# Expert results kept in queue order and gathered per node, against results scattered to the nodes; three epochs of tiles against four

## The chip, the cores and the metric

One of the eight cores of a Trainium2 chip runs the kernel. The metric is device time in microseconds (us) for one execution. TensorE (PE) does the matrix products, VectorE (DVE) elementwise work, ScalarE (ACT) activations and copies out of PSUM, GpSimd (POOL) issues indirect DMAs, and SyncE (SP) issues most of the plain DMAs. All data is float32.

## The reference

12500 nodes with 256 features, 212500 edges sorted by target. A graph layer is followed by a mixture of experts in which each node takes the two best of eight experts:

```python
msgs = features[edge_src] * edge_weight[:, None]         # features = layernorm(x)
agg  = segment_sum(msgs, edge_dst, num_segments=12500)
x    = x + einsum('ni,oi->no', agg, W) + b
xf   = layernorm(x)
probs = softmax(xf @ gate_w + gate_b)                    # 8 experts
top2_vals, top2_idx = top_k(probs, 2)
out  = sum over the two experts e of a node:
         probs[e] * (gelu(xf @ w1[e] + b1[e]) @ w2[e] + b2[e])
x    = x + out
```

## The kernel before

**Groups and turns.** The edges are cut into 208 groups of 1024. A plan (`plan`, line 149) is made when the program is built: a list of turns, and every engine walks through the same list in its own program order. Turns 0 to 207 are "busy": in turn t POOL issues the eight indirect DMAs (128 rows of 256 features each) that gather the source rows of group t (`gather`, line 447), PE multiplies the rows of group t-1 by a mask of weights to sum them (`sums`, line 776, 16 matmuls of line 783), and DVE adds the sums of group t-2 into `acc`. POOL may run up to three groups ahead, as there are `R = 3` buffers `rows`: `gather(t)` waits for the sums of group t-3. Turns from 208 on are the tail, without groups.

**Tiles and parts.** A tile is 128 nodes, 98 in all. Once the sums of a tile are whole, it goes through `linear` (graph matmul), `node` (layer norm, DVE), `gate` (logits). Some tiles together (2 to 8) are a part: `softmax`, `choose`, `place` run once for a part on DVE and give each choice its row in the queue of its expert. PE then sorts each tile's rows by expert (`sort`), ACT stores the sorted tile in a DRAM buffer `stage`, and SP copies the run of each expert to the queues in DRAM, `slots` (`copy_runs`, line 552: eight copies a tile, line 568, with addresses from registers).

**Items.** A block of 128 rows of one expert's queue is an item. An item is loaded by SP (rows `xi` and the 512 KB of `w1`; lines 592 and 595), turned by PE (line 847), multiplied up (line 860), put through gelu by ACT (line 1054), multiplied down (line 876), and finished by DVE in `result` (line 1435). The plan lets one or two items take a step in a busy turn, and two or three in a tail turn. At the end of an epoch (some parts together) the open blocks are filled with blank rows, so that each epoch has whole items: four epochs of 30, 32, 22 and 14 tiles give 67 + 71 + 51 + 35 = 224 items.

**Results.** Each row of an item carries the number of its node. `result` reads it into `result_i`, and POOL scatters the 128 finished rows of the item to their nodes in a DRAM tensor `results` with an indirect DMA (`scatter_result`, line 475, line 477 in the profile), in its program order two turns later in the busy turns and one turn later in the tail. When all items of an epoch are there, SP loads for one tile a turn the two result rows of each node (`got`) and the node's own row (`res`), `load_results`, line 597; DVE adds the three (`add_results`), SP stores the tile. What is left in the tail goes in batches of four tiles (`load_batch`, line 609). The tiles of the last epoch, the late ones, come after everything else (`finish_late`, line 643). There are four buffers `y_sb` for finished items: `result(i)` waits until the scatter of item i-4 has landed.

## Time and profile before

| what | value |
|---|---|
| median of 3 runs | 2654.87 us (2648.48 to 2655.98) |
| profiled execution, its own time | 2653.09 us |
| its span, first to last instruction | 2651.2 us |
| PE busy | 2118.5 us, 80% |
| POOL busy | 1819.5 us, 69% |
| DVE busy | 1464.6 us, 55% |
| ACT busy | 664.3 us, 25% |
| mean granted TensorE clock | 0.898 of full |
| turn 24 begins (POOL's first gather of group 24) | 278.60 us |
| turn 157 begins | 1771.52 us |
| turn 207 begins | 2372.68 us |
| last sums of PE end, about | 2399 us |

A busy share is an average over stages. An engine's busy time doesn't count the time between two DMAs that it issues, in which it prepares the next: for POOL, idle time put down to "issue" is work too. A line "idle before <-X" tells what ended the waits of a group of instructions, with the total of each.

### The profile page before, as it was taken

To read this page: it belongs to the slowest core of one execution; us is meant where nothing else is said; L and a number is where in the kernel's file an instruction comes from. 1 tells how busy PE (TensorE), PEld (TensorE's weight loads), DVE (VectorE), ACT (ScalarE), POOL (GpSimd) and SP (SyncE) were. 2 spreads that over 40 slices of the span, in tenths; PEclk is the share of its full clock that TensorE was granted. 3 is DMA by queue.
4 is the path that set the end of the run, shared out by engine and by line. 5 is a ranking of instruction groups with operands and counts; after the bars stand their busy time and mean duration, and the time that the engine had idled before them with its cause. 6 is when DMAs were issued, how large, how long until landed. Compare 5 with 4: busy or idle time off the path is not lost.

```text
span 2651.2 us, 47128 instructions
## 1 busy us (share of the span) xinstructions
PE 2118.5 (80%) x11356; PEld 1664.7 (63%) x11357; DVE 1464.6 (55%) x6118; ACT 664.3 (25%) x1932; POOL 1819.5 (69%) x1905
## 2 busy tenths in 40 slices
PE   4666776698689699987788789799898887996595
PEld 3444454476477577765566566577777766775485
DVE  7888454465365364464466375364556565574243
ACT  2332121122122123222122122123232222322232
POOL 7666777777777777777777777777777776770021
PEclk8767898899899899998889899899999988998798
DMA  8766846867758768858879868869788887985596
GB/s 290 242 199 213 250 141 190 262 205 240 238 187 256 251 205 283 287 175 275 279 223 315 269 210 273 257 190 319 256 259 284 286 281 248 322 267 165 168 369 220
DMA packets 304874, 652.64 MB, mean 246 GB/s; under 512 B 61364, under 2 KB 196182, under 8 KB 291926
## 3 DMA queue, kind: packets, MB, share of 16 engines
q1 hardware_dynamic: 171812, 356.59, 40.0%
q0 software_dynamic: 90624, 247.58, 30.7%
q10 hardware_dynamic: 42162, 45.37, 4.9%
q8 instruction: 102, 1.67, 0.3%
q14 instruction: 174, 1.43, 0.2%
HBM read 548.25 MB, written 210.23 MB: 286 GB/s over the span
## 4 chain that ended last, share of the span: by engine, by line
PE 27%; POOL 24%; DVE 14%; issue 13%; DMA 11%; SPq 9%; DVEq 1%; ACT 1%; ACTq 0%; POOLq 0%
POOL rows L450 22%; PE bank L783 9%; PE bank L876 8%; SPq L568 6%; PE bank L860 6%; DMA slots<-stage 5%; POOL results L477 2%; DMA results<-y_sb,result_i 2%; DVE spread L1237 2%; DMA rows<-xhat,src_t 1%; DVE bn L1216 1%; DMA xi<-slots 1%; DMA stage<-sorted_x 1%; PE bank L803 1%; PE bank L811 1%
## 5 line engine op out<-in xcount | busy, mean ns | idle before, releaser
L450 POOL DMA_INDIRECT rows<-xhat,src_t x1488 | 1425.9, 958 | 468.4 <-issue 448.5
L783 PE MATMUL bank<-rows,spread 128*80 128x256 f32 x3328 | 890.1, 428 | 222.7 <-DMA rows<-xhat,src_t 151.2
L783 PEld LDWEIGHTS bank<-rows,spread 128*80 128x80 f32 x3328 | 557.7, 171 | 517.5 <-issue 187.6
L876 PE MATMUL bank<-w,hT 128*128 x1792 | 457.5, 401 | 53.0 <-DVE y_sb L1448 33.0
L860 PEld LDWEIGHTS bank<-xiT,w 128*128 128x128 f32 x3584 | 442.8, 195 | 32.5 <-DMA w<-in_w 8.7
L860 PE MATMUL bank<-xiT,w 128*128 128x128 f32 x3584 | 446.8, 279 | 12.2 <-DMA w<-in_w 7.0
L876 PEld LDWEIGHTS bank<-w,hT 128*128 128x128 f32 x1792 | 339.5, 200 | 111.2 <-issue 69.5
L1250 DVE TENSOR_TENSOR acc<-acc,bank 128x160 f32 x208 | 66.9, 322 | 616.8 <-PE bank L773 557.0
L1054 ACT ACTIVATE hT<-bank,b1T 128x128 f32<-128x128 f32 x896 | 255.8, 368 | 597.2 <-PE bank L860 523.7
L477 POOL DMA_INDIRECT results<-y_sb,result_i x224 | 222.6, 994 | 259.7 <-DVE y_sb L1448 206.4
L1237 DVE TENSOR_SCALAR spread<-iota_w,dst_rel,wgt 128x80 f32<-128x80 f32 x1488 | 365.2, 339 | 0.1
L1443 DVE CAST result_i<-xi 128x1 int32 x224 | 34.4, 153 | 392.8 <-PE bank L876 298.2
L450 POOL DMA_INDIRECT rows<-in_x,src_t x176 | 168.3, 956 | 78.6 <-issue 51.0
L1002 ACT ACTIVATE sums_n<-bank 80x256 f32<-80x256 f32 x186 | 69.8, 375 | 492.3 <-PE bank L783 492.1
L847 PE MATMUL bank<-ident,xi 128*128 128x128 f32 x448 | 89.2, 282 | 77.7 <-DMA xi<-slots 77.6
L1008 ACT ACTIVATE xs<-x_t,shift,rstd 128x256 f32<-128x256 f32 x98 | 59.1, 603 | 347.5 <-DVE shift L1287 338.2
L811 PE MATMUL bank<-xs,sort_mask 128*128 128x272 f32 x392 | 130.3, 415 | 17.0 <-DVE sort_mask L1391 12.1
L1015 ACT ACTIVATE sorted_x<-bank 128x272 f32<-128x272 f32 x196 | 77.4, 395 | 203.8 <-PE bank L811 187.9
L773 PE MATMUL bank<-ident,sums_n 80*128 80x80 f32 x416 | 68.8, 247 | 66.2 <-ACT sums_n L1000 46.4
L1042 ACT ACTIVATE xiT<-bank 128x256 f32<-128x256 f32 x224 | 88.9, 397 | 119.6 <-PE bank L847 118.0
L803 PE MATMUL bank<-gnn_wT,acc 128*128 128x256 f32 x392 | 106.9, 396 | 10.8 <-DVE acc L1250 10.6
L847 PEld LDWEIGHTS bank<-ident,xi 128*128 128x128 f32 x448 | 57.5, 144 | 89.4 <-DMA xi<-slots 82.9
(175 smaller groups left out, 1694.7 us busy)
## 6 DMA issues: line engine op xcount, KB each, us to landing
w<-in_w SPq DMA_DIRECT2D x224, 512.0 KB
slots<-stage SPq DMA_DIRECT2D x784, 136.0 KB
xi<-slots SPq DMA_DIRECT2D x224, 136.0 KB, 4.7
stage<-sorted_x ACTq DMA_DIRECT2D x98, 272.0 KB
rows<-xhat,src_t POOLq DMA_INDIRECT x1488
got<-results SPq DMA_DIRECT2D x73, 256.0 KB, 5.6
x_t<-in_x SPq DMA_DIRECT2D x97, 128.0 KB
x_d<-x_t ACTq DMA_DIRECT2D x97, 128.0 KB
```

The costliest lines, as they stand in the source:

```text
L450: pool.indirect_dma_start(rows[q][:, c, :], None, x if g < RAW else xhat, bass.IndirectOffsetOnAxis(ap=src_t[:, g * CG + c:g * CG + c + 1] ...
L477: pool.indirect_dma_start(results, bass.IndirectOffsetOnAxis(ap=result_i[i % YB][:], axis=0), y_sb[i % YB][:], None).then_inc(y_out[i % YB ...
L568: sp.dma_start(slots[bass.ds(b, P), :], stages[t % STAGES][bass.ds(a, P), :]).then_inc(runs_in, 16)
L783: done = nc.tensor.matmul(B_SUM[0:W, 0:D], spread[g % 2][:, c, :], rows[q][:, c, :], start=c == 0, stop=c == CG - 1)
L803: done = nc.tensor.matmul(B_NODE[:, 0:D], tile(t)[:, k, :], gnn_wT[:, k, :], start=k == 0, stop=k == KD - 1)
L811: nc.tensor.matmul(B_SORT[:, 0:XW], sort_mask[t % 2][:, h * P:(h + 1) * P], xs[:, t % XR, :], start=True, stop=True).then_inc(sort_done, 1)
L847: done = nc.tensor.transpose(B_XI[:, b * P:(b + 1) * P], xi[i % XI][:, b * P:(b + 1) * P], ident[:])
L860: done = nc.tensor.matmul(bank[:, j * P:(j + 1) * P], w1[:, i % W1B, b, j * P:(j + 1) * P], xiT[i % 2][:, b, :], start=b == 0, stop=b == K ...
L876: done = nc.tensor.matmul(bank[:, 0:D], hT[i % 2][:, j, :], w2[:, bass.ds(e, 1), j, :].rearrange("p o f -> p (o f)"), start=j == 0, stop=j ...
L1042: nc.scalar.activation(xiT[i % 2][:].rearrange("p k n -> p (k n)"), B_XI[:, 0:D], ACT.Copy).then_inc(xiT_ready, 1)
L1054: done = nc.scalar.activation(hT[i % 2][:, j, :], bank[:, j * P:(j + 1) * P], ACT.Gelu, bias=b1T[:, bass.ds(e * KH + j, 1)])
L1237: done = nc.vector.tensor_scalar(spread[g % 2][:, c, :], iota_w[:], dst_rel[:, g * CG + c:g * CG + c + 1], w8[:, c:c + 1] if g < RAW else ...
```

## The change

The result rows are no longer scattered. A finished item is stored as it is, in queue order, to a DRAM tensor `yq` by a plain DMA that ACT issues (`store_y`), one turn after the item's `result`. For the first 84 tiles POOL instead gathers, for each node, its two result rows from `yq` with two indirect DMAs a tile (`gather_results`). The row numbers are worked out on DVE: `place` keeps each choice's queue block and row (nine more instructions a part), SP stores and reloads the list of items of an epoch (`store_list`, `load_list`), and `index_results` finds the item of each block (six instructions a tile). The 35 items of the last epoch are scattered as before.

The epochs are 54, 30 and 14 tiles: 115 + 67 + 35 = 217 items. Tiles 0 to 49 are fetched one a turn in turns 158 to 207, tiles 50 to 83 in nine batches in turns 212 to 220; before, tiles 0 to 61 were fetched in the busy turns, and 22 tiles in the tail.

In the tail, two tiles may pass `linear` and `gate` in one turn, the orders of PE, ACT and DVE are rewritten, and from tile 92 on POOL issues four of the eight run copies (`copy_some_runs`). One part more of the routing lies in the busy turns. The tail has 16 turns (208 to 223) and had 17. The late tiles' adds go four tiles at once.

```diff
-EPOCH_SIZES = ((6, 8, 8, 8), (8, 8, 8, 8), (8, 6, 4, 4), (4, 4, 4, 2))
+EPOCH_SIZES = ((6, 8, 8, 8, 8, 8, 8), (8, 8, 6, 4, 4), (4, 4, 2, 2, 2))
...
-BATCH, BATCHES, LATE_BATCH = 4, 3, 3
+BATCH, BATCHES, LATE_BATCH = 4, 3, 4
...
+SHARED = (range(0, 4), range(4, 8))
...
-            t.results += [s[0] for s in back.steps if s[0] >= 0 and s[0] not in result_at]
+            t.results += [s[0] for s in back.steps if s[0] >= FIRST_LATE and s[0] not in result_at]
...
+            t.queued = [s[0] for s in turns[-1].steps if 0 <= s[0] < FIRST_LATE]
...
+        while index_next < LATE and len(t.index) < (1 if busy else BATCH):
+            if not result_at.get(FIRST_ITEM[EPOCH_OF[PART_OF[index_next]] + 1] - 1, tau) < tau:
+                break
...
+            def gather_results(t, to, done):
+                if t in EPOCH_TILES:
+                    results_done(t)
+                pool.wait_ge(indexed, t + 1)
+                for c in range(2):
+                    pool.indirect_dma_start(to[:, c, :], None, yq[0:FIRST_ITEM[EPOCH_OF[PART_OF[t]] + 1] * P], bass.IndirectOffsetOnAxis(ap=gather_i[:, t, c:c + 1], axis=0)).then_inc(done, 16)
...
+                    for u in ([t.stage] if t.stage >= 0 else []) + t.quick:
+                        if u >= FIRST_SHARED:
+                            copy_some_runs(pool, u, pool_runs_in)
+                    if t.batch >= 0:
+                        gather_batch(plan, t, fast, first_batched)
+                    elif t.busy:
+                        for u in t.fetches:
+                            if u >= CB:
+                                pool.wait_ge(res_ready, u - CB + 1)
+                            gather_results(u, got[u % CB], got_in[u % CB])
...
                 sp.dma_start(res[b][0:n, :], x1_d[t * P:t * P + n, :]).then_inc(res_in[b], 16)
-                sp.dma_start(got[b][0:n], result_pairs[t * P:t * P + n]).then_inc(got_in[b], 16)
...
+            def store_y(i):
+                act.wait_ge(y_ready, i + 1)
+                act.dma_start(yq[i * P:(i + 1) * P], y_sb[i % YB][:]).then_inc(y_kept[i % YB], 16)
...
                 if i >= YB:
-                    dve.wait_ge(y_out[i % YB], 16 * (i // YB))
+                    if i - YB < FIRST_LATE:
+                        dve.wait_ge(y_kept[i % YB], block_moves(i % YB) + 16 * (i // YB))
+                    else:
+                        dve.wait_ge(y_out[i % YB], late_stores(i % YB, i))
                 dve.wait_ge(y_summed, i + 1)
-                nc.vector.tensor_copy(result_i[i % YB][:], xi[i % XI][:, bass.ds(e + C_ID, 1)]).then_inc(result_i_ready, 1)
+                if i >= FIRST_LATE:
+                    nc.vector.tensor_copy(result_i[i % YB][:], xi[i % XI][:, bass.ds(e + C_ID, 1)])
...
+            def index_results(t):
+
+                m = EPOCH_OF[PART_OF[t]]
+                if t in EPOCH_TILES:
+                    dve.wait_ge(list_moved, 32 * (m + 1))
+                here = slice(FIRST_ITEM[m], FIRST_ITEM[m + 1])
+                hit = item_hit[:, 0:EPOCH_ITEMS[m]]
+                for c in range(2):
+                    then(nc.vector.scalar_tensor_tensor(hit, item_all[:, here], block_of[:, t, c:c + 1], item_row[:, here],
+                                                        op0=ALU.is_equal, op1=ALU.mult))
+                    then(nc.vector.tensor_reduce(item_of[:, c:c + 1], hit, axis=AX.X, op=ALU.add))
+                then(nc.vector.tensor_tensor(item_of[:], item_of[:], row_of[:, t, :], op=ALU.add))
+                nc.vector.tensor_copy(gather_i[:, t, :], item_of[:]).then_inc(indexed, 1)
+                dve.wait_ge(indexed, t + 1)
...
                 if t.linear >= 0:
-                    add_x(t.linear)
                     node(t.linear, fast)
+                if t.place >= 0:
+                    place(t.place)
+                for a, _, _, _ in t.steps[:1]:
+                    if a >= 0:
+                        result(a, fast)
...
```

Two places show the move on POOL. The first is the gather phase. Before, from the start of the fast path on (`rows` is the group's buffer, `results` the scattered rows):

```order
L450 DMA rows<-in_x,src_t 128x256 x152
L450 DMA rows<-xhat,src_t 128x256 x88
L477 DMA results<-y_sb,result_i 27136x256
L450 DMA rows<-xhat,src_t 128x256 x8
L477 DMA results<-y_sb,result_i 27136x256
L450 DMA rows<-xhat,src_t 128x256 x8
L477 DMA results<-y_sb,result_i 27136x256
```

The same place in the changed program (`got` takes the result rows of a tile):

```order
L519 DMA rows<-in_x,src_t 128x256 x152
L519 DMA rows<-xhat,src_t 128x256 x1096
L560 DMA got<-yq,gather_i 128x256 x2
L519 DMA rows<-xhat,src_t 128x256 x8
L560 DMA got<-yq,gather_i 128x256 x2
L519 DMA rows<-xhat,src_t 128x256 x8
```

Up to group 158 nothing stands between POOL's gathers any more, and after it two result gathers stand behind each group of eight.

The second place is the end of POOL's work. Before (the last groups, then the scatters of the tail):

```order
L450 DMA rows<-xhat,src_t 128x256 x8
L477 DMA results<-y_sb,result_i 27136x256
L450 DMA rows<-xhat,src_t 128x256 x8
L477 DMA results<-y_sb,result_i 27136x256
L450 DMA rows<-xhat,src_t 128x256 x8
L477 DMA results<-y_sb,result_i 27136x256 x42
```

In the changed program (the last of its run copies, then scatters of late items and batches of four tiles):

```order
L500 DMA slots<-stage 16x2176
L547 DMA results<-y_sb,result_i 27136x256 x3
L560 DMA rows<-yq,gather_i 128x256 x8
L547 DMA results<-y_sb,result_i 27136x256 x3
L560 DMA rows<-yq,gather_i 128x256 x8
L547 DMA results<-y_sb,result_i 27136x256 x3
L560 DMA got<-yq,gather_i 128x256 x8
L547 DMA results<-y_sb,result_i 27136x256 x3
```

The scatters of the last turns now stand in threes between eight gathers each.

## Rows read from the trace of the kernel before

**Rows 1.** Head and part 1 of the page: busy us, share, instructions of each engine

```profile
span 2651.2 us, 47128 instructions
PE 2118.5 (80%) x11356; PEld 1664.7 (63%) x11357; DVE 1464.6 (55%) x6118; ACT 664.3 (25%) x1932; POOL 1819.5 (69%) x1905
```

**Rows 2.** POOL's waits in turns 24 to 206: engine, line, releaser, total us, times, longest

```profile
POOL rows L450 <- PE bank L783: 11.4, 14, 7.0
POOL results L477 <- DVE y_sb L1448: 3.0, 10, 0.3
```

**Rows 3.** POOL's groups, turns 24 to 156: count | busy us, mean ns | idle before

```profile
L450 POOL DMA_INDIRECT rows<-xhat,src_t x1064 | 1017.9, 957 | 324.2 <-issue 321.7 <-PE bank L783 2.4
L477 POOL DMA_INDIRECT results<-y_sb,result_i x115 | 115.8, 1007 | 35.0 <-issue 32.9 <-DVE y_sb L1448 2.1
```

**Rows 4.** POOL's groups, turns 157 to 206 (two gathers of turn 207 with them)

```profile
L450 POOL DMA_INDIRECT rows<-xhat,src_t x402 | 387.0, 963 | 129.6 <-issue 120.7 <-PE bank L783 9.0
L477 POOL DMA_INDIRECT results<-y_sb,result_i x68 | 67.6, 994 | 20.7 <-issue 19.8 <-DVE y_sb L1448 0.9
```

**Rows 5.** Windows: length, busy us of PE, PEld, DVE, ACT, POOL; clock; DMA share; GB/s

```profile
278.60:1770.90 1492.30, 1214.87 (x6358) 938.21 (x6359) 777.10 (x3201) 338.02 (x994) 1133.40 (x1179) 0.91 0.75 238
1770.90:2372.70 601.80, 538.38 (x3014) 436.51 (x3013) 350.03 (x1432) 167.15 (x506) 452.03 (x469) 0.94 0.84 276
1800.00:2000.00 200.00, 184.14 (x1046) 148.81 (x1044) 110.89 (x462) 59.38 (x179) 151.86 (x159) 0.97 0.85 278
2399.00:2519.40 120.40, 67.28 (x357) 55.48 (x355) 36.62 (x158) 26.92 (x79) 11.46 (x12) 0.80 0.51 159
2519.40:2626.00 106.60, 102.49 (x666) 93.92 (x666) 45.55 (x148) 35.56 (x125) 24.98 (x27) 0.96 0.89 312
2626.00:2651.00 25.00, 0.00 (x0) 0.00 (x0) 10.74 (x28) 0.00 (x0) 0.79 (x1) 0.54 0.69 223
```

**Rows 6.** PE's waits: turns 24 to 156 the first row, turns 157 to 206 two

```profile
PE bank L783 <- DMA rows<-xhat,src_t: 145.9, 48, 7.1
...
PE bank L847 <- DMA xi<-slots: 15.7, 6, 7.4
PE bank L783 <- DMA rows<-xhat,src_t: 5.3, 2, 2.9
```

**Rows 7.** Timeline of PE: sums two turns apart, three item steps between them

```profile
2271.79 3.65 PE L783 MATMUL bank<-rows,spread 128*80 128x256 f32 x16
2294.16 3.62 PE L783 MATMUL bank<-rows,spread 128*80 128x256 f32 x16
```

**Rows 8.** Timeline of PE in the tail: items turned, with idle before and releaser

```profile
2445.86 0.69 PE L847 MATMUL bank<-ident,xi 128*128 128x128 f32 x2 [7.63 <-DMA xi<-slots]
2473.62 0.69 PE L847 MATMUL bank<-ident,xi 128*128 128x128 f32 x2 [6.54 <-DMA xi<-slots]
2519.43 0.69 PE L847 MATMUL bank<-ident,xi 128*128 128x128 f32 x2 [20.14 <-DMA xi<-slots]
2598.29 0.38 PE L847 MATMUL bank<-ident,xi 128*128 128x128 f32 x2
2602.02 0.38 PE L847 MATMUL bank<-ident,xi 128*128 128x128 f32 x2
```

**Rows 9.** Timeline of SP's queue in the tail: start, us of issuing, DMAs

```profile
2494.62 14.91 SPq L568 DMA_DIRECT2D slots<-stage  x16
2637.20 8.95 SPq L656 DMA_DIRECT2D out_nodes<-xs  x14
```

**Rows 10.** DVE's groups by line, whole span: count | busy us, mean ns

```profile
L1454 DVE TENSOR_TENSOR res<-res,got 128x256 f32<-128x256 f32 x68 | 28.9, 425 | 2.3
L1367 DVE TENSOR_TENSOR cand<-mask,pos 128x64 f32<-128x64 f32 (+3 forms) x32 | 6.9, 215 | 1.1
L1368 DVE TENSOR_REDUCE place_f<-cand 128x8 f32<-128x64 f32 (+3 forms) x32 | 6.5, 204 | 1.1
```

**Rows 11.** Timeline of ACT's queue: a plain 128 KB store issued

```profile
1880.18 0.34 ACTq L1026 DMA_DIRECT2D x_d<-x_t  x1
```

More of the change, by code:

```diff
@@ L173, in plan @@
                 lin += 1
+                if with_sums and not busy and lin < NT:
+                    t.linear2 = lin
+                    lin_at[lin] = tau
+                    lin += 1
         if not with_sums and lin < NT and lin not in refill_at:
@@ L182, in plan @@
                 gate += 1
+                if with_sums and not busy and gate < NT and lin_at.get(gate, tau) < tau and PART_OF[gate] == k:
+                    t.gate2 = gate
+                    gate_at[gate] = tau
+                    gate += 1
         for k in range(NK):
@@ L264 @@
 (PLAN, FIRST_BATCHED), (PLAN_GENERAL, GENERAL_BATCHED) = plan(True), plan(False)
+FIRST_SHARED = min(u for t in PLAN if not t.busy for u in ([t.stage] if t.stage >= 0 else []) + t.quick)
 TWO_BANKS = min(step[1] for t in PLAN[NG + 2:] for step in t.steps if step[1] >= 0)
 def freed_before(g):
-    return sum(t.linear >= 0 for t in PLAN[:g + 2])
+    return sum((t.linear >= 0) + (t.linear2 >= 0) for t in PLAN[:g + 2])
 for _g in range(NG):
@@ L357, in build @@
         node_rows = [rows[2][:, i, :] for i in range(CG)] + [a[:] for a in res]
+        late_pairs = [rows[i // 4][:, i % 4 * 2:i % 4 * 2 + 2] for i in range(R * 4)] + [a[:] for a in got]
+        assert CG == 2 * LATE_BATCH and len(late_pairs) >= NT - LATE
         TB = len(pairs)
@@ L1065, in tail_turn @@
                     copy_xnT(t.gate)
+                for i in t.queued:
+                    store_y(i)
+                for _, b, _, _ in t.steps[:1]:
+                    if b >= 0:
+                        gelu(b, fast)
+                if t.gate2 >= 0:
+                    copy_xnT(t.gate2)
+                for _, _, c, _ in t.steps[:1]:
+                    if c >= 0:
+                        copy_xiT(c)
+                if t.linear >= 0:
+                    normalise(t.linear)
+                    store_x1(t.linear)
                 if t.choose >= 0:
                     exponent(t.choose)
-                for _, b, c, _ in t.steps:
+                if t.sums >= 0:
+                    copy_sums(t.sums)
+                for _, b, c, _ in t.steps[1:]:
                     if b >= 0:
@@ L1500, in tail_turn @@
                         combine(u)
+                for u in t.index:
+                    index_results(u)
                 if t.listing >= 0:
@@ L1503, in tail_turn @@
                 if t.late:
[L1504 to L1505 removed]
+                    for u in range(LATE, NT, LATE_BATCH):
+                        combine_late(u, min(NT, u + LATE_BATCH))
             def turns(plan, fast):
@@ L1541, in turns @@
                         combine(u)
+                    for u in t.index:
+                        index_results(u)
                     if t.softmax >= 0:
```

196 lines of the change are left out of this document (141 added, 55 removed).

## Prediction

> **What bounds the kernel now.** I read the page's head first: PE is busy for 80% of the span, POOL for 69% [rows 1], which seems to name PE. POOL's own waits say otherwise. From turn 24 to turn 206, 2094 us, POOL waited 11.4 us for PE and 3.0 us for DVE in all [rows 2]. The rest of its idle time is "issue", about 0.3 us ahead of each of its DMAs. Its grouped rows then give the price of one indirect DMA: in turns 24 to 156 the 1064 gathers take 1017.9 + 324.2 = 1342.1 us, 1.26 us each, and the 115 scatters 115.8 + 35.0 = 150.8 us, 1.31 us each [rows 3]. Together that is 1492.9 us, and the window lasts 1492.3 us [rows 5]: POOL issues without a pause, and the gather phase lasts as long as POOL has indirect DMAs to issue. PE is second: in the same window it waited 145.9 us for gathered rows [rows 6]. In turns 157 to 206 PE waited only 5.3 us for them, and more for items [rows 6]; there the two are nearly level. The tail is bound by neither at first (PE is busy 67.3 of 120.4 us between the last sums and the last part's first item), and by PE from then on (102.5 of 106.6 us) [rows 5].
>
> **Turns 24 to 156: scatters gone.** The plan gives POOL nothing but the 8 gathers of each of these 133 turns. The 115 scatters go: -150.8 us [rows 3]. ACT issues a plain store for each item instead, at 0.34 us of its queue [rows 11], and ACT is busy 338 of 1492 us [rows 5], so I cost the store at nothing. What waits behind it: ACT holds the next item's gelu until the stored item is `y_ready`, at most one `result` late, and PE's next `down` needs that same result anyway.
>
> What is late next is PE. Without scatters a turn takes POOL 8 x 1.26 = 10.1 us. PE's 1214.9 us [rows 5] would fill 90.6% of 1342 us; it has filled 92.1% in a dense stretch (184.1 of 200 us) [rows 5]. So the average fits, but not each stretch. Where three item steps fall on two turns, PE's sums follow each other at 22.4 us for two turns, with no wait for rows [rows 7], 2.2 us more than POOL's 20.2. In the new plan 58 of the 133 turns are of this kind: runs of 8, 6, 8, 6, 8 and 22 turns. At 1.1 us a turn that is 64 us if nothing absorbs it, and 0 if all is absorbed. POOL may be three groups ahead, so PE can fall back about one turn, 10 us, before POOL stops; the short runs (at most 9 us) are then free, and only the run of 22 costs, 24 - 10 = 14 us. Turns with `place`, longer by nine DVE instructions of 0.2 us each [rows 10], break into the slack of others. I take +35 us, the middle of the two bounds. First stretch: -150.8 + 35 = -116 us.
>
> The Trainium skill speaks against this term: its page "DMA: Bandwidth & Descriptors", section "Issuing engines are not separate DMA queues", says that starting DMAs on several engines saves only the sequencer's issue time, usually small beside the DMA. By that rule the term would be about nothing; the rows say that here the issue time, 1.3 us by 115, is what the phase consists of, so I keep -116.
>
> **Turns 157 to 206: gathers added.** The 68 scatters go: 67.6 + 20.7 = 88.3 us [rows 4]. From turn 158 on two result gathers stand behind each group: 49 turns by 2 = 98. Taken as row gathers without their waits for PE, (387.0 + 129.6 - 9.0) / 402 = 1.26 us [rows 4], they cost 123.8 us. Net +35 us, a turn of 12.6 us. SP loses the loads of `got`, which doesn't matter. DVE gains `index_results`, six instructions of about 0.2 us, with their hand-overs some 1.5 us a turn. PE needs 538.4 / 50 = 10.8 us of work a turn [rows 5], which leaves 1.8 us of slack for stalls on items and late DVE turns; it has had 15.7 us of waits for items there [rows 6]. Between 0 and 1.5 x 50 / 3 = 25 us may show; I take +8. Second stretch: +43 us.
>
> The skill's page "SBUF — State Buffer", section "Who interferes with whom", adds that a DVE instruction with two SBUF inputs blocks a GpSimd instruction that reads SBUF; the indexing has such instructions. The mean gather goes from 957 to 963 ns as DVE's share goes from 52% to 58% [rows 3 to 5]; at that slope 12 points more are some 12 ns a DMA, an estimate of 6 us over these turns, and it lies inside the bounds above.
>
> **Turns 207 on: the routing in the tail.** Between the last sums and the last part's first item lie five turns now (208 to 212) and four afterwards, as two tiles pass `linear` and `gate` in one turn and one part more was routed before: 120.4 us / 5 = 24 us a turn [rows 5], so -24. SP's sixteen run copies for two tiles take 14.9 us [rows 9], and with three such rounds PE waits 7.6, 6.5 and 20.1 us for items [rows 8]. POOL now issues half of them. No trace shows a register-addressed copy on POOL: between SP's 0.93 us and its own 1.3 us for an indirect DMA, eight copies take it 7.5 to 10.4 us, and both halves must have landed before the next tile. So a round saves up to 7 us or, with POOL's register loads, nothing; I take 0, the nearer to POOL's own row, and keep -15 to +10 for the range.
>
> **The last run of items.** By the plans 27 items are left when the last part opens, now 25. At 3.73 us an item (2602.02 - 2598.29) [rows 8]: +7.5 us. In this run POOL has, in a turn of three items, three scatters and eight result gathers, 11 x 1.27 = 14.0 us, against PE's 11.2; and DVE eight adds at 0.43, 24 index instructions at 0.24 with the gaps, and three results of about 1.1, some 12.5 us [rows 10]. Eight such turns are 22 us over PE's pace if POOL paces them all; the run today is already 106.6 - 25 x 3.73 = 13 us longer than PE's pace [rows 5, 8], part of which is the same time. I take +12. The bytes don't forbid it: 34 tiles instead of 22 pass here, 6 MB more, 19 us at 312 GB/s [rows 5], a price of the same size for the same turns and not a second one.
>
> **The end.** After the last scatter, 25 us [rows 5] of loading 14 tiles and storing them; SP's stores take 9 of these [rows 9]. Adds four tiles at a time lie in front of the stores' own pace: 0. Tail: -24 + 7.5 + 12 = -4.5 us.
>
> **Sum.** -116 + 43 - 4.5 = -77 us. Against the profiled execution's own 2653.1 us that is 2576; the median of the runs shown is 1.8 us above that execution, so I forecast 2577 for a median.
>
> **The rivals.**
> - PE and the engines behind it hold today's pace in turns 24 to 156, because its idle time is latency (copies on ACT, masks on DVE) and not lack of rows. For it: PE is busy in 81% of that window only, and only 146 us of its idle time is a wait for rows [rows 5, 6]. Against it: 92% in a dense stretch [rows 5]. If nothing at all were won there, the other terms stay: 2653 + 43 - 4.5 = 2692, slower. It decides once the first stretch gains less than 39 us, that is, if PE can't be busier than 1214.9 / (1492.3 - 39) = 84%. With half the gain it is about 2634, faster still.
> - POOL and DVE take turns in the last run instead of overlapping: the batch's adds wait for POOL's gathers, the next results for the adds. A turn is then 14.0 + 12.5 = 26.5 us, eight turns cost 8 x (26.5 - 14.0) = 100 us more, 2677. Against it: a batch is gathered one turn ahead of its adds, and four `y_sb` lie between POOL and DVE.
> - PE keeps up with POOL except in the run of 22 turns, and the run copies gain: 14 instead of 35, 0 instead of 8, and -15: 2577 - 44 = 2533.
> - The change doesn't do what it says (the stores on ACT queue up, `result` waits for its buffers): near no change, 2650.
>
> **Chances.** My forecast with 2550 to 2605: 0.50. Half the first gain, 2605 to 2647: 0.19. All of it, near 2533: 0.16. Today's PE pace, near 2692: 0.08. POOL and DVE in turns, near 2677: 0.05. No change: 0.02. A measurement of this kernel can tell 0.3%, 8 us, from no change. Faster by more: 0.50 + 0.19 + 0.16 = 0.85, less 0.01 for the edge of the second case, 0.84; within: the 0.02 and edges of its neighbours, 0.05; slower: 0.13 of the two less the edge, 0.11. The range for 8 in 10 runs from 2530, where the third case lies, to 2632, which leaves out the slower cases and the upper part of the second.
>
> **What would show it.** In the changed profile turn 157 should begin near 1771.5 - 116 = 1656 us, and turn 207 near 2300. Step by step: POOL's gathers still 1.26 us apart with waits for PE of about 35 us up to turn 156 (0 is the third case, over 110 the first rival); result gathers at 1.26 us each, 12.6 us a turn; 97 us from the last sums to the last part's first item; some 126 us for the last run. The forecast is wrong if POOL's waits for PE swallow the scatters' time, or if the last run's items come much slower than every 4.7 us.

## The result and the profile after

The changed kernel takes 2642.84 us (median of 8 runs, 2632.93 to 2650.36), the kernel before 2653.4 us (median of 8). The ratio is 0.9954, with a 95% interval of 0.9933 to 0.9975: faster by half a per cent, where 2577 us was forecast. The profiled execution's own time is 2648.2 us, its span 2646.6, and the mean granted clock 0.897, beside 0.898 before.

The head of the changed kernel's page and its part 1 (busy us, share, instructions of each engine), to hold beside [rows 1]:

```profile
span 2646.6 us, 46928 instructions
PE 2072.6 (78%) x11178; PEld 1629.8 (62%) x11179; DVE 1590.4 (60%) x6566; ACT 655.6 (25%) x1900; POOL 1809.6 (68%) x1909
```

The busy shares of PE and POOL have hardly moved; DVE has 126 us more. The stages tell more. The turn starts are those of POOL's first gather of a group, the last part's first item is where PE ends its longest wait for an item in the tail:

| stage | before, us | forecast, us | after, us |
|---|---|---|---|
| start to turn 24 | 278.6 | 278.6 | 280.1 |
| turns 24 to 156 | 1492.9 | 1377 | 1432.2 |
| turns 157 to 206 | 601.2 | 644 | 642.1 |
| turn 207 to PE's last sums | 26.5 | 26.5 | 32.9 |
| to the last part's first item | 120.3 | 96 | 94.7 |
| to the last scatter | 106.4 | 126 | 137.3 |
| to the end | 25.4 | 25.4 | 27.3 |

The first stretch and the last run of items are where the forecast missed. POOL's groups of the changed kernel, turns 24 to 156 (one row) and 157 to 206 (two), answer to [rows 3] and [rows 4]; the columns are count, busy us, mean ns, and idle time before with what ended it:

```profile
L519 POOL DMA_INDIRECT rows<-xhat,src_t x1064 | 1018.4, 957 | 412.1 <-issue 314.6 <-PE bank L881 97.5
...
L519 POOL DMA_INDIRECT rows<-xhat,src_t x400 | 386.9, 967 | 132.7 <-issue 119.8 <-PE bank L881 12.0 <-DVE gather_i L1604 0.9
L560 POOL DMA_INDIRECT got<-yq,gather_i x98 | 94.3, 962 | 29.9 <-issue 29.3 <-DVE res L1610 0.3 <-DVE gather_i L1604 0.3
```

The scatters are gone from the first row's stretch, and 97.5 us of waits for PE have come in their place, where 2.4 us stood. PE waited little for gathered rows now, but for items. Its waits in turns 24 to 156 (engine, line, releaser: total us, times, longest), against [rows 6], and below them the wait for items in the kernel before:

```profile
PE bank L945 <- DMA xi<-slots: 76.0, 7, 23.4
PE bank L881 <- issue: 47.2, 33, 3.5
PE bank L881 <- DMA rows<-xhat,src_t: 27.1, 11, 5.3
```

```profile
PE bank L847 <- DMA xi<-slots: 24.4, 5, 7.3
```

Rows fell from 145.9 to 27.1 us; items rose from 24.4 to 76.0, one wait of 2.4 us and six of 7 to 23. The chain that ended last says the same for the whole span: first before, then after.

```profile
PE 27%; POOL 24%; DVE 14%; issue 13%; DMA 11%; SPq 9%; DVEq 1%; ACT 1%; ACTq 0%; POOLq 0%
```

```profile
PE 27%; DVE 20%; DMA 16%; SPq 15%; issue 11%; POOL 9%; ACT 1%; DVEq 1%; ACTq 0%; POOLq 0%
```

POOL's share has gone to SP's queue, to DMAs and to DVE. SP's queue had no row of its waits ahead of the prediction. Here are two of its waits in turns 24 to 156, L483 for the copies of the tile before to land, L500 for the sorted tile itself, and below them the same two in the kernel before (L562, L568):

```profile
SPq L483 <- DMA slots<-stage: 111.6, 49, 4.2
...
SPq L500 <- DMA stage<-sorted_x: 22.8, 12, 5.6
```

```profile
SPq L562 <- DMA slots<-stage: 76.0, 45, 3.5
...
SPq L568 <- DMA stage<-sorted_x: 30.1, 17, 3.8
```

49 times SP was held by its own last copies, 12 times by a sorted tile that wasn't there; 60 tiles pass here. In the kernel before it had been held by its own copies 45 times already, 76.0 us in all. The longest of PE's seven stops shows what this does to PE. SP's queue (start, us of issuing, DMAs), and PE's timeline at the same place:

```profile
1414.78 5.94 SPq L500 DMA_DIRECT2D slots<-stage  x8
...
1424.42 5.96 SPq L500 DMA_DIRECT2D slots<-stage  x8
1434.38 4.44 SPq L667 DMA_DIRECT2D slots<-blank  x8
1443.45 0.36 SPq L684 DMA_DIRECT2D xi<-slots  x1
```

```profile
1422.62 0.38 PE L920 MATMUL bank<-ident,xs 128*128 128x128 f32 x2
1446.38 0.69 PE L945 MATMUL bank<-ident,xi 128*128 128x128 f32 x2 [23.38 <-DMA xi<-slots]
```

PE had finished all it could do at 1423 us. SP was then still copying the last tile of the part, had blanks to fill in (this part ends the epoch), and loaded the part's first item at 1443. The chain of waits for an earlier part (start, us, what) shows what lies between the copies of two tiles:

```profile
1211.32 4.73 DMA slots<-stage
...
1222.19 3.71 DMA slots<-stage
...
1231.60 4.12 DMA slots<-stage
...
1241.45 3.81 DMA slots<-stage
```

About 4 us from the last of eight copies until it has landed, and 6 us of issuing: SP needs some 10 us a tile and can't be faster while each tile waits for the one before. Over the whole stretch, by SP's timeline, a tile that its predecessor held up began 10.5 us after it in the mean (9.4 to 12.0), and 10.6 us in the kernel before. There a turn took POOL 11.2 us (1492.9 / 133), a little longer than that; a turn of eight gathers takes it 10.1.

### The profile page after: what moved, and what is told of

It reads as the page before. It is cut to its first block, busy times and chain, and to the rows that moved or that the text cites. A ratio compares the mean times of both kernels' runs of the same rounds, so it can differ in the third digit from the quotient of the medians.

```text
span 2646.6 us, 46928 instructions
## 1 busy us (share of the span) xinstructions
PE 2072.6 (78%) x11178; PEld 1629.8 (62%) x11179; DVE 1590.4 (60%) x6566; ACT 655.6 (25%) x1900; POOL 1809.6 (68%) x1909
## 4 chain that ended last, share of the span: by engine, by line
PE 27%; DVE 20%; DMA 16%; SPq 15%; issue 11%; POOL 9%; ACT 1%; DVEq 1%; ACTq 0%; POOLq 0%
SPq L500 13%; DMA slots<-stage 10%; PE bank L881 9%; POOL rows L519 8%; PE bank L974 7%; PE bank L958 6%; DMA stage<-sorted_x 3%; DVE spread L1362 2%; DVE bn L1341 1%; PE bank L901 1%; POOL got L560 1%; DMA xi<-slots 1%; SPq L450 1%; PE bank L945 1%; DVE square_n L1409 1%
## 5 line engine op out<-in xcount | busy, mean ns | idle before, releaser
L881 PE MATMUL bank<-rows,spread 128*80 128x256 f32 x3328 | 869.7, 421 | 150.0 <-issue 77.9
L881 PEld LDWEIGHTS bank<-rows,spread 128*80 128x80 f32 x3328 | 549.4, 169 | 431.9 <-issue 210.6
L974 PE MATMUL bank<-w,hT 128*128 x1736 | 438.3, 398 | 56.9 <-DVE y_sb L1589 34.9
L958 PEld LDWEIGHTS bank<-xiT,w 128*128 128x128 f32 x3472 | 428.8, 195 | 30.8 <-DMA w<-in_w 7.0
L958 PE MATMUL bank<-xiT,w 128*128 128x128 f32 x3472 | 432.7, 279 | 11.6 <-DMA w<-in_w 5.8
L1162 ACT ACTIVATE hT<-bank,b1T 128x128 f32<-128x128 f32 x868 | 248.3, 368 | 701.4 <-PE bank L958 501.0
L974 PEld LDWEIGHTS bank<-w,hT 128*128 128x128 f32 x1736 | 326.4, 198 | 110.6 <-issue 71.3
L1586 DVE TENSOR_TENSOR y_sb<-bank,b2B 128x256 f32<-128x256 f32 x217 | 91.7, 423 | 190.4 <-PE bank L974 171.0
L909 PE MATMUL bank<-xs,sort_mask 128*128 128x272 f32 x392 | 132.5, 421 | 31.2 <-DVE sort_mask L1528 27.1
L560 POOL DMA_INDIRECT got<-yq,gather_i x124 | 119.9, 967 | 37.8 <-issue 36.3
```

The source lines that it names most:

```text
L560: pool.indirect_dma_start(to[:, c, :], None, yq[0:FIRST_ITEM[EPOCH_OF[PART_OF[t]] + 1] * P], bass.IndirectOffsetOnAxis(ap=gather_i[:, t, c ...
L881: done = nc.tensor.matmul(B_SUM[0:W, 0:D], spread[g % 2][:, c, :], rows[q][:, c, :], start=c == 0, stop=c == CG - 1)
L909: nc.tensor.matmul(B_SORT[:, 0:XW], sort_mask[t % 2][:, h * P:(h + 1) * P], xs[:, t % XR, :], start=True, stop=True).then_inc(sort_done, 1)
L958: done = nc.tensor.matmul(bank[:, j * P:(j + 1) * P], w1[:, i % W1B, b, j * P:(j + 1) * P], xiT[i % 2][:, b, :], start=b == 0, stop=b == K ...
L974: done = nc.tensor.matmul(bank[:, 0:D], hT[i % 2][:, j, :], w2[:, bass.ds(e, 1), j, :].rearrange("p o f -> p (o f)"), start=j == 0, stop=j ...
L1162: done = nc.scalar.activation(hT[i % 2][:, j, :], bank[:, j * P:(j + 1) * P], ACT.Gelu, bias=b1T[:, bass.ds(e * KH + j, 1)])
```

## The experiments

Three explanations were tested. Theory 1: SP's chain of run copies took the scatters' place as the pace of the turns that sort. Theory 2: PE's own uneven turns, with three groups of lookahead. Theory 3: what the change added, the stores on ACT and the longer `place`. Each run below stands beside runs of the kernel before on the same chip; there were three chips, so where medians of different runs are compared, the ratios are the surer guide. Kernels whose turns 24 to 156 are identical took 1432.2, 1421.5 and 1436.2 us there in their one profiled execution each (the changed kernel, the half gathers and the moved indexing below), so a difference of under 15 us in that stretch is not read.

### The run copies in two halves, in the changed kernel and in the one before

```diff
-            runs_done(eng, t)
...
-            for e in SHARED[done is pool_runs_in] if t >= FIRST_SHARED else range(NX):
+            for half in range(2):
+                if t >= FIRST_SHARED and half != (done is pool_runs_in):
+                    continue
+                half_done(eng, t, half)
+                for e in SHARED[half]:
...
```

Here `half_done(eng, t, half)` waits until that half of tile t-1 has landed; the second half has a semaphore of its own.

> The changed kernel, with the run copies of a tile in two halves (experts 0 to 3, 4 to 7), each of which waits only for the same half of the tile before it, in place of all eight copies waiting for all eight. Nothing is left out. Theory 1 (the chain of run copies on SP, some 6.0 us of issuing and 4 us of landing a tile, 10.4 us in all, took the scatters' place as the pace of the turns that sort): SP's beat falls to 7 to 8.5 us a tile, PE's waits for items in turns 24 to 156 fall from 76 us to under 30, POOL's waits for PE there from 97 us to 30 to 60, turn 157 begins at 1650 to 1680 instead of 1712, and the whole comes to 2575 to 2610. Theory 2 (PE's own long turns, those with place and with two steps, with only three groups of lookahead): PE's waits for items fall too, but turn 157 begins at 1700 to 1712 and the whole stays at 2630 to 2645.

> The kernel before, with the same two halves of run copies. Theory 1: before, POOL with its scatters was slower (11.4 us a turn) than SP's chain (10.7 us a tile), so a faster chain is worth little: turn 157 begins at 1760 to 1771, the whole 2640 to 2655, the gain from the tail alone. If instead the chain already held the turns up before, the gain is like that of the changed kernel, 35 us or more.

In the changed kernel: 2608.69 us, ratio 0.9851 (0.9833 to 0.9868). In the kernel before: 2652.26 us, ratio 0.9997 (0.9981 to 1.0013). The same edit is worth 34 us by the medians (1% by the ratios) after the change and nothing ahead of it. In the changed kernel turns 24 to 156 took 1390.3 us, 42 less, and turn 157 began at 1669.4. SP's waits there with halves (L483 and L485 for the two halves to land, L509 for the sorted tile), and POOL's group:

```profile
SPq L509 <- DMA stage<-sorted_x: 51.9, 35, 5.7
...
SPq L485 <- DMA slots<-stage: 20.1, 6, 3.7
...
SPq L483 <- DMA slots<-stage: 0.9, 3, 0.4
```

```profile
L529 POOL DMA_INDIRECT rows<-xhat,src_t x1064 | 1014.8, 954 | 372.8 <-issue 317.4 <-PE bank L891 55.4
```

SP now waits for sorted tiles, so it follows the turns instead of leading them; two tiles in a row that were ready took it 13.78 us. PE's waits for items fell to this:

```profile
PE bank L955 <- DMA xi<-slots: 22.9, 5, 9.4
```

In the kernel before, POOL's rows are those of [rows 3] within 2 us, with the same 2.4 us of waits for PE: there POOL's 11.2 us a turn hid the chain. Theory 1 holds for 42 of the 90 us that the stretch lies above the 1342 us that the forecast took for POOL's gathers alone.

Turn by turn, the 55.4 us that POOL still waits for PE with the halves stand in two places: 26.3 us in turns 73, 90, 107 and 124, each three turns behind a `place`, and 26.1 us in turns 137 to 149, in the dense run of 22 turns with three item steps on two turns.

### The kernel before without its scatters

```diff
                     for i in t.results:
-                        scatter_result(i)
+                        if i >= KEPT:
+                            scatter_result(i)
```

`KEPT` is 138, the items of epochs 0 and 1. `result` no longer waits for their scatters, and SP loads the pairs of rows from another tensor.

> The kernel before without the scatters of the first 138 items (epochs 0 and 1); the result rows of tiles 0 to 61 are read from another tensor instead, so the output is not the reference's. No store on ACT, no indexing, no longer place. Theories 1 and 2 (what stands behind POOL was there before the change): turn 157 begins at 1700 to 1725, as in the changed kernel, the gain in turns 24 to 156 is 50 to 70 us of 151. Theory 3 (what the change added, the stores on ACT's queue and nine instructions in place, ate the gain): turn 157 begins at 1635 to 1670. The whole: 2565 to 2600 by theories 1 and 2, near 2510 by theory 3.

2577.88 us, ratio 0.9743 (0.9719 to 0.9767). Turns 24 to 156 took 1420.6 us, turn 157 began at 1698.3. Its POOL group and PE's waits for items:

```profile
L456 POOL DMA_INDIRECT rows<-xhat,src_t x1064 | 1015.5, 954 | 402.5 <-issue 316.0 <-PE bank L791 86.5
```

```profile
PE bank L855 <- DMA xi<-slots: 74.9, 7, 19.6
```

Seven waits, 74.9 us, against seven and 76.0 in the changed kernel, though nothing had been added. Of 151 us of scatters, 72 came back. Theory 3 is not needed for the stops.

### A fourth buffer of rows

```diff
-R = 3
+R = 4
...
-XR = 16
+XR = 15
...
-CB = 6
+CB = 4
...
```

> The changed kernel with four buffers of gathered rows in place of three (got and res with four in place of six, xs with 15 in place of 16; the plan is the same turn by turn). Theory 2 (PE's work is uneven over a part's 17 turns and POOL may run only three groups ahead): POOL's waits for PE in turns 24 to 156 fall from 97 us to under 60, turn 157 begins 30 to 50 us earlier, the whole comes to 2595 to 2615. Theory 1: PE waits for items at the opening of each part whatever POOL holds ready, but a further group of lookahead absorbs 10 us of each such stop as well, so up to 40 us is possible if PE can catch up in the turns that follow, and nothing if SP's chain paces those: 2600 to 2643. Where the gain is under 10 us, lookahead is not the bound.

2620.85 us, ratio 0.9888 (0.9871 to 0.9906). Ten of its 22 us lie ahead of turn 24 (which began at 270.0, not 280.1). Turns 24 to 156 took 1421.2 us, inside what single executions differ by, with 79.6 us of PE's waits for items and 93.2 of POOL's for PE. Theory 2 in this form falls: lookahead is not what bounds the stretch while SP's chain paces it.

### What was left once SP was out of the way: four runs on the halves

The first spreads the items up to turn 117 (the first plus line), the second adds the fourth buffer, the third thins the dense run too (the second plus line), the fourth takes the new instructions out of `place`. There are ten of them by the diff and the trace, not nine as the section on the change says; without them the result rows are gathered from wrong places, so of that kernel only turns 24 to 156 are read.

```diff
-        n_steps = (1 + (waiting > 6 and tau % 2 == 0)) if busy else 2 if NK - 1 not in sent_at else 3
+        n_steps = (1 + (waiting > (10 if tau < 118 else 6) and tau % 2 == 0)) if busy else 2 if NK - 1 not in sent_at else 3
...
+        n_steps = (1 + (waiting > (10 if tau < 118 else 6) and tau % (3 if 118 <= tau < 158 else 2) == 0)) if busy else 2 if NK - 1 not in sent_at else 3
```

```diff
-                if t0 < LATE:
-                    qp = queue_pos[:, 0:n, :]
...
+                if k == 0:
+                    then(nc.vector.memset(block_of[:], 0.0))
...
```

> The changed kernel with the two halves of run copies, and a plan that lets two items step in one turn only where more than 10 (not 6) are waiting, up to turn 118, so that the items of a part spread over the turns in which PE had none. Nothing is left out, and turns 157 on are the same. With SP's chain out of the way, 58 us of POOL's waits for PE were left in turns 24 to 156. If they come from PE's bursts (two steps a turn, then turns of none, with the long turns of place in between), the bursts up to turn 118 go and 10 to 25 us with them: turn 157 at 1645 to 1660, the whole 2583 to 2600. If they come from place's own chain on DVE, nothing moves: 2605 to 2612.

> The changed kernel with the two halves of run copies and four buffers of gathered rows. Four buffers alone gave 11 us in turns 24 to 156, since SP's chain paced the turns then. If what is left with the halves is PE's uneven work, a fourth group absorbs more now: 15 to 35 us beyond the halves, the whole 2565 to 2592. If lookahead is worth the same as without the halves: 2585 to 2595 (22 us as there, 10 of them at the start).

> The changed kernel with the two halves, and a plan that spreads the items further: two steps in a turn only where over 10 are waiting up to turn 117, and in one turn of three, not of two, from 118 to 157 (the run of 22 turns in which PE's sums and steps took 21 to 23 us for two turns). Three tiles fewer are gathered in busy turns, three more in the tail. If that dense run is the other half of what was left (26 us of POOL's waits in turns 137 to 149): turns 24 to 156 take 1365 to 1378 us instead of 1390, turns 157 to 206 up to 10 more as later items move there, the whole 2585 to 2600. If not: 1388 or more.

> The changed kernel with the two halves of run copies, and without the nine new instructions of place on DVE: block and row of each choice are constants set once, so the result rows gathered are the wrong ones and the output is not the reference's; only turns 24 to 156 are read. If DVE's unbroken block (choose, place, listing, with PE's masks behind it) makes the turns of place long: each block is 2.5 us shorter, POOL's waits behind place (26 of 58 us) halve, turns 24 to 156 take 1372 to 1384 us instead of 1390. If the long turns come from PE's own prefix sums and waits: 1386 to 1394.

| kernel | median, us | ratio and interval | turns 24 to 156 | POOL's waits for PE there |
|---|---|---|---|---|
| halves | 2608.69 | 0.9851 (0.9833 to 0.9868) | 1390.3 | 55.4 |
| halves, spread to turn 117 | 2596.5 | 0.9791 (0.9765 to 0.9817) | 1390.4 | 54.2 |
| halves, four buffers | 2583.26 | 0.9741 (0.9724 to 0.9759) | 1379.3 | 43.3 |
| halves, spread to turn 157 | 2584.82 | 0.9729 (0.9701 to 0.9757) | 1381.2 | 40.9 |
| halves, no new instructions in `place` | 2578.9 | 0.9713 (0.9687 to 0.9739) | 1374.1 | 36.3 |

The bursts up to turn 117 hold nothing up; the 12 us between the first two medians lie in no stage of the two profiles and are left open. With four buffers the median falls by 25 us, of which 10 lie ahead of turn 24 (269.3 instead of 279.2); the 11 in this stretch are under what is read, and no more than the fourth buffer gave without the halves. Without the ten instructions the stretch is 16 us shorter, only just over what is read, but POOL's waits behind the turns of `place` go with it, from 26.3 to 7.2 us, while those of turns 137 to 149 stay (24.6). The changed kernel's timeline of DVE shows how, at the `place` that ends the epoch, the longest (start, us, line, operation):

```profile
1321.23 0.21 DVE L1473 COPY count_et<-bank 128x64 f32<-128x64 f32 x1
...
1322.79 0.22 DVE L1487 TENSOR_TENSOR queue_pos<-pos,bank 128x64 f32<-128x64 f32 x1
...
1324.90 0.17 DVE L1496 CAST row_of<-part_i 128x16 f32<-128x16 int32 x1
...
1334.62 0.34 DVE L1526 TENSOR_SCALAR first_choice<-iota_s,place_f 128x256 f32<-128x256 f32 x1
...
1336.09 1.93 DVE L1362 TENSOR_SCALAR spread<-iota_w,dst_rel,wgt 128x80 f32<-128x80 f32 x8
```

From 1321.2 to 1335.5 DVE works without a pause at `place` and the list of items, 2.3 us of it (L1487 to L1496) new; the masks `spread` that PE's next sums need stand behind all of it. The thinner dense run took 9 us from this stretch, with POOL's waits in turns 137 to 149 down from 26.1 to 14.5, and 11 from turns 157 to 206 (627.3 instead of 638.8), with three tiles' gathers moved to the tail. For the first stretch alone 9 us is under what is read; the 24 us of the median, half of which came with the first spread, are not.

All three at once, without touching `place`:

> The same spread plan with the halves and four buffers of gathered rows; nothing is left out. With halves and four buffers alone 2583. If the spread plan and the lookahead take different waits: 2565 to 2578. If they take the same ones: 2578 to 2588.

2564.05 us, ratio 0.9659 (0.9631 to 0.9687), turns 24 to 156 in 1361.1 us with 24.0 us of POOL's waits for PE. Here the four buffers are worth 20 us of the stretch (1381.2 without them). The kernel leaves nothing out and is the fastest version here, 79 us below the changed kernel: a little below what was expected if the spread plan and the lookahead take different waits.

### Nine of the ten new instructions moved back

```diff
                 dve.sem_inc(routed, 1)
...
+                if t0 < LATE:
+                    for c, mk in enumerate((m1, m2)):
+                        then(nc.vector.tensor_tensor(cd, mk, qp, op=ALU.mult))
...
```

> The changed kernel, with eight of the nine new instructions of place moved behind the point at which place lets SP and POOL go on (`routed`); nothing is left out. The kernel before without its scatters was 12 us faster in turns 24 to 156 than the changed kernel. If the nine instructions are the cause (six parts by some 2 us in front of the routing): turns 24 to 156 take 1418 to 1425 us instead of 1432, the whole 2625 to 2636. If it is the stores on ACT: 1429 to 1435, the whole as before, 2638 to 2645.

2644.65 us, ratio 0.9973 (0.9955 to 0.9992), turns 24 to 156 in 1440.0 us. No gain, and the conclusion that was attached to that (then it is the stores) does not follow: in DVE's order `spread` stands behind the instructions in this kernel too. Taking them away, above, gave 16 us.

### Epochs and gathers apart

```diff
-EPOCH_SIZES = ((6, 8, 8, 8, 8, 8, 8), (8, 8, 6, 4, 4), (4, 4, 2, 2, 2))
+EPOCH_SIZES = ((6, 8, 8, 8), (8, 8, 8, 8), (8, 6, 4, 4), (4, 4, 4, 2))
```

> The changed kernel with the four epochs of the kernel before (30, 32, 22, 14 tiles, 224 items), so that of the change only the gathers and the tail are left. 62 tiles are gathered in busy turns (30 of them in turns 107 to 136), 22 in the tail. Theory: in turns 107 to 136 POOL at 12.6 us a turn is slower than SP's chain and PE (10.8), 30 x 1.8 = 54 us more; turns 158 to 174 have no result gathers and win 17 x 1.8 = 31 back; the last run of items has three batches less for POOL, 10 to 25 us less; seven items more, 10 to 20 us. The whole 2630 to 2665, so the three epochs are worth 0 to 20 us. If the epochs were the main part of the change, 2670 or more.

And the reverse edit in the kernel before:

> The kernel before with the three epochs of the changed one (54, 30, 14 tiles, 217 items), still with scatters: the fourth corner beside before, the changed kernel and the changed kernel with four epochs (2679). If epochs and gathers act on their own, three epochs win 36 us here too: 2610 to 2625. If the three epochs are worth their 36 us only because they move result gathers from POOL's slow turns to the tail, they win little here, where SP loads the results: seven scatters (9 us) and seven items less, twelve tiles more in the tail: 2640 to 2665.

The changed kernel with four epochs: 2679.17 us, ratio 1.0097 (1.0079 to 1.0115). The kernel before with three: 2649.0 us, ratio 0.9993 (0.9982 to 1.0004). The gathers with the rewritten tail, on four epochs, cost 1%, the three epochs alone are worth nothing measurable, and only together do they win half a per cent. With four epochs 60 result gathers stand in turns 107 to 136; turns 24 to 156 then took 1496.4 us, as long as with the scatters and 64 us longer than in the changed kernel where 54 were expected, while turns 157 to 206 gained 22 and not 31, so the whole came above the 2665 expected. A 54-tile epoch moves those gathers behind turn 157.

### The last run of items: half of the gathers, then the indexing

```diff
...
-                    gather_results(u, pairs[(u - first_batched) % TB], batch_got[q])
+                    gather_results(u, pairs[(u - first_batched) % TB], batch_got[q], 1)
...
```

> The changed kernel; the 34 tiles fetched in batches in the tail gather only the first of their two result rows (the second keeps what the buffer held, so the output is not the reference's). POOL's turn in the last run falls from 14.8 us to 3 x 1.31 + 4 x 1.26 = 9.0 us, under PE's 11.2. If POOL paces the last run: from the first item of the last part to the last scatter 140 us fall to 112 to 118, the whole 2615 to 2625. If DVE does (adds, indexing, results: about 12.5 us a turn): 125 to 132 us, the whole 2627 to 2637.

2635.0 us, ratio 0.9938 (0.9919 to 0.9957). The last run took 135.2 us instead of 137.3, longer than either branch of the expectation had it. Its POOL group of scatters there, and PE's waits in the last run, first with half the gathers and then in the changed kernel:

```profile
L547 POOL DMA_INDIRECT results<-y_sb,result_i x28 | 27.4, 979 | 70.8 <-DVE y_sb L1589 70.8
```

```profile
PE bank L974 <- DVE y_sb L1589: 11.8, 3, 5.3
PE bank L974 <- issue: 8.0, 4, 3.2
```

```profile
PE bank L974 <- DVE y_sb L1589: 11.4, 3, 5.5
PE bank L974 <- issue: 8.9, 4, 3.3
```

POOL, with 30 gathers in this run instead of 60, now waits 70.8 us for DVE's results, and PE's waits are unchanged. POOL was nearly as long as the turn, and not its cause. The changed kernel's timeline of DVE in one turn of the run:

```profile
2555.86 0.35 DVE L1589 TENSOR_SCALAR y_sb<-y_sb,xi 128x256 f32<-128x256 f32 x1
2556.13 0.42 DVE L1608 TENSOR_TENSOR res<-res,got 128x256 f32<-128x256 f32 x1
...
2559.31 0.28 DVE L1600 SCALAR_TENSOR_TENSOR item_hit<-item_all,block_of,item_row 128x67 f32<-128x67 f32 x1
...
2565.41 0.17 DVE L1604 CAST gather_i<-item_of 128x2 int32<-128x2 f32 x1
2566.42 0.15 DVE L1584 CAST result_i<-xi 128x1 int32 x1 [0.84 <-DVE gather_i L1604]
```

Eight adds (3.2 us) and four indexings (6.3 us) stand between two results, 10.2 us; PE, which has two banks for finished items, runs dry at its end. So the indexing was moved out (of the second epoch's tiles two a turn from turn 190 on, the rest in turns 208 to 211):

```diff
-        while index_next < LATE and len(t.index) < (1 if busy else BATCH):
+        early = with_sums and tau >= 190
+        while index_next < LATE and len(t.index) < (BATCH if not busy else 2 if early else 1):
-            if not result_at.get(FIRST_ITEM[EPOCH_OF[PART_OF[index_next]] + 1] - 1, tau) < tau:
+            if not (early and EPOCH_OF[PART_OF[index_next]] == 1) and not result_at.get(FIRST_ITEM[EPOCH_OF[PART_OF[index_next]] + 1] - 1, tau) < tau:
...
```

> The changed kernel, with index_results of the tiles of the second epoch two a turn from turn 190 on and the rest in turns 208 to 211, so that none is left in the last run of items (nothing is left out; index_results needs the list of items and not the results). With half of the result gathers gone the last run stayed at 135 us, so POOL alone does not pace it; DVE's block of eight adds and four indexings, 9.5 us between two results, may. If DVE does, with POOL's 14.0 us a turn close behind: the last run 126 to 132 us instead of 137. If POOL is not close: 113 to 122. If neither: 135 or more. Two indexings a turn in turns 190 to 207 cost 0 to 20 us. The whole 2625 to 2645.

2661.55 us, ratio 1.0037 (1.0023 to 1.0052). The last run fell to 124.1 us: DVE had paced it. POOL is next: from 2583.45 to 2597.44 us it issues one turn's eleven DMAs without a pause, 14.0 us. But turns 157 to 206 took 655.0 us (642.1), and the way from the last sums to the last part's first item 106.1 (94.7): the two places that the indexing went to cost 13 and 11 us, together more than the 13 won. With all four edits at once:

> The changed kernel with four edits that leave nothing out: the two halves of run copies, four buffers of gathered rows, the early indexing and the late eight instructions of place. Halves and four buffers together gave 2583. If the other two act on other stretches and on their own: 5 to 8 us in the last run, 8 to 12 at place: 2562 to 2577. If place is hidden once SP's chain is short: 2575 to 2583.

2601.86 us, ratio 0.981 (0.9777 to 0.9843), 19 us worse than the halves and four buffers without the other two edits. Its last run is 14 us shorter (122.3 instead of 136.6), but turns 24 to 156 took 13 us more, and the way from turn 207 to the last part's first item 29 more (152.7 instead of 123.7). The expectation took the early indexing's 5 to 8 us in the last run and forgot its price elsewhere, as the run above showed beside it.

## Why the prediction missed, step by step

**What bounds the kernel.** POOL's DMAs set the pace up to turn 206, as read from [rows 2, 3, 5]. "PE is second" was the step that failed. SP's chain was second, 10.6 us a tile beside turns of 11.2 us, and it was in no row because POOL's and PE's waits were read and SP's own were not; that it was held 45 times stood in the trace of the kernel before.

**Turns 24 to 156.** Scatters gone, -150.8: the size was right (POOL's own work is 1018.4 + 314.6 = 1333 us). The counter-term, +35 for PE falling behind, was mis-sized: the stretch lies 90 us above the 1342 of the forecast, and POOL's waits for PE, which were to be about 35 us, came to 97.5. Of these, 42 go when SP's chain is halved, which no term or rival had. Another 26 stand behind `place`, whose added instructions the prediction had break "into the slack of others"; 19 of them go with these instructions. The dense run of 22 turns holds 26, for which it took 14. That the short runs of two-step turns are free was right once SP's chain was out of the way. (The +35 was called the middle of its bounds, 0 and 64, which would be 32; this moves nothing.) The store on ACT at nothing isn't contradicted: without the stores and without `place`'s additions the stretch took 1420.6 us, 12 us less, which is under what is read; in the changed kernel's trace nothing there waits for one of the 117 stores to land, and issuing one takes ACT's queue 0.36 us in the median. A run without the stores alone was not made.

The Trainium skill, "DMA: Bandwidth & Descriptors", section "Issuing engines are not separate DMA queues", says that DMAs started on several engines save only the time of starting them, which it calls usually small beside the DMA itself. By that rule the term would have been about nothing. With the items' stores started on ACT the stretch lost 61 us, and with the scatters left out altogether 72 of 151, so the measurement decides against it, though only down to the next chain.

**The rivals.** "PE and the engines behind it hold today's pace" gave 2692, with the point of decision at a gain of 39 us. The gain was 61. The size is near its half-way case, 2634 (the 2605 to 2647 that had a chance of 0.19), but the cause is SP, which that rival didn't name, so this is no success of the rival; that PE's idle time was "latency" and "not lack of rows" was right in kind. Its bound did not hold: with the halves PE is busy for 85% of the stretch (1186.4 of 1390.2 us), over the 84% at which it put the limit. Of the others, POOL and DVE in turns would have made the last run some 226 us (126 + 100), and it took 137.3; PE keeping up but for one run would have left 14 us of waits in the first stretch, where 97.5 stood; and "near no change, 2650" is close in time only, as its stores that queue up and hold `result` are not in the trace.

**Turns 157 to 206.** +43 forecast, +40.9 measured, by the forecast's own terms: 98 result gathers at (94.3 + 29.9) / 98 = 1.27 us. The slope that the prediction set beside the Trainium skill's page "SBUF — State Buffer", section "Who interferes with whom", gave an estimate of 12 ns a DMA; the mean gather went from 963 to 967 ns with DVE at 69% (441 of 642 us), a third of it.

**The tail.** One routing turn fewer, -24: measured -25.6. The run copies at 0 stand, but not for the reason given: POOL starts one every 0.66 us (2396.37, 2397.03, 2397.69 us), less than the 0.93 to 1.3 assumed, and PE waited 32.3 us for items here where it had waited 35.0, as POOL's half waited for sorted tiles (42.3 us) and for landing (30.3 us) all the same. The last run was forecast at 126 us and took 137.3, and here the mechanism was wrong behind a number that looked near: POOL's 14.0 us a turn was put down as the pace, DVE's 12.5 beside it as covered. DVE's block of 9.5 us of adds and indexing between two results was the cause of 13 us, and POOL came close behind it. The two items more, put at 7.5 us, were mis-sized too: PE is busy for 115.3 us of this run instead of 102.5, with 52 more matmuls and a granted clock of 0.93 instead of 0.96. The 6.4 us more from turn 207 to the last sums and the 1.9 at the end had no term and stay open; in kernels with the same plan there the former stage took 25.7 to 34.5 us.

**The sum.** -116 became -60.7, +43 became +40.9, and -4.5 became +13.6 (6.4 - 25.6 + 30.9 + 1.9). With 1.5 us at the start that is -4.7 us of span, 2651.2 to 2646.6. The time lies above the range's 2632: the range ended at the half-way case of the first rival, and had no room for a chain that wasn't read.

## What to carry to other kernels

When an edit relieves the engine that paces a phase, list every chain that repeats once a turn, issue queues and their waits for landing included, and give each its period: the gain ends at the second longest. Such a chain can be measured ahead of the change by leaving the pacer's work out of the old kernel; that one run gave 72 of 151 us here. And a pacer named by its busy time is settled only by taking load off it, since an engine that is merely about as long as the turn looks the same.

## What the runs showed of the hardware

Eight register-addressed copies from DRAM to DRAM, 136 KB each, took SP 5.9 to 7.1 us to issue, and the last landed 3.7 to 4.7 us later (the rows of the chain above). The same copies start 0.66 us apart on POOL and 0.77 us apart on SP (1226.19, 1226.96, 1227.73 us). The Trainium skill, "DMA: Bandwidth & Descriptors", "Anatomy of one DMA — SWDGE (gpsimd) path", states about 2 us of fixed time for a DMA that GpSimd issues, most of it the write's receipt. Issued by POOL, the copies here took 3.6 us from issue to landing in the median, so this trace has 1.6 us more than that (out, queue, count, KB each, us to landing):

```profile
slots<-stage POOLq DMA_DIRECT2D x24, 136.0 KB, 3.6
```

SP's wait for landing fell from 111.6 to 21.0 us (20.1 + 0.9) when each half waited only for its own.
